# Expert layer: every expert over every token, or tokens sorted into 23 slot tiles with gathered weights

**Trace summary.** The page is one execution under the profiler, slowest core; times in us unless marked ns, Lnnn a source line. Parts: engine busy times, 40 slices in busy tenths (PEclk is TensorE's granted clock), DMA queues, the critical chain, the costliest instruction groups (busy, mean ns, idle before and its releaser), DMA issues. The chain is left out here.

```text
span 1265.6 us, 14552 instructions
## 1 busy us (share of the span) xinstructions
PE 1111.3 (88%) x5639; PEld 679.4 (54%) x5654; DVE 601.8 (48%) x1269; ACT 394.3 (31%) x630; POOL 65.2 (5%) x82
## 2 busy tenths in 40 slices
PE   1799999998599999999587647899769999999997
PEld 0333333333366666667233315655537888888886
DVE  4222222222524535534569975989943433334443
ACT  1100000001365654435387721334332222222210
POOL 2200000000200000000000362000000000000000
PEclk9899999999789999999798977799879999999998
DMA  7999999942601110000100004000010111111001
GB/s 294 414 405 399 392 394 391 400 201 105 259 8 67 60 75 1 1 1 2 61 1 1 1 0 184 1 1 1 1 50 1 50 50 50 50 50 51 1 1 66
DMA packets 18339, 143.62 MB, mean 113 GB/s; under 512 B 3439, under 2 KB 3439, under 8 KB 11488
## 3 DMA queue, kind: packets, MB, share of 16 engines
q1 hardware_dynamic: 17136, 142.52, 28.5%
q10 hardware_dynamic: 1136, 0.18, 0.1%
HBM read 140.46 MB, written 2.10 MB: 113 GB/s over the span
## 5 line engine op out<-in xcount | busy, mean ns | idle before, releaser
L1740 DVE TENSOR_TENSOR f_hl<-f_hp,f_hh 128x512 fp32r<-128x512 f32 x36 | 24.9, 692 | 163.4 <-ACT f_hh L1778 163.4
L608 PE MATMUL a_en<-a_ctT,a_xnT 128*64 128x512 f32 x384 | 90.3, 613 | 8.4 <-ACT a_xnT L544 8.4
L1769 ACT ACTIVATE f_sa<-f_a 128x512 f32<-128x512 f32 x36 | 21.6, 599 | 233.4 <-PE f_a L1791 233.4
L651 PE MATMUL a_out<-a_ctx,a_a 128*64 128x512 f32 (+1 forms) x416 | 91.1, 594 | 0.0
L808 DVE TENSOR_REDUCE b_nmax<-b_sc 128x1 f32<-128x512 f32 x64 | 44.2, 691 | 69.4 <-PE b_sc L917 69.4
L935 PEld LDWEIGHTS b_av<-b_vT,b_wT 128*128 128x128 f32 x512 | 62.8, 193 | 22.6 <-ACT b_wT L861 18.7
L935 PE MATMUL b_av<-b_vT,b_wT 128*128 128x64 f32 x512 | 71.2, 283 | 0.0
L854 ACT ACTIVATE b_wts<-b_sc,b_nmax 128x512 f32<-128x512 f32 x64 | 44.0, 687 | 63.0 <-DVE b_nmax L808 63.0
L651 PEld LDWEIGHTS a_out<-a_ctx,a_a 128*64 128x64 f32 (+1 forms) x416 | 29.2, 137 | 61.5 <-issue 61.5
L1791 PE MATMUL f_y<-exp_wh,f_hh 128*128 128x512 f32 x144 | 58.8, 409 | 3.6 <-DVE X L1728 3.0
L638 PE MATMUL a_wsb<-a_ctx,a_wz 128*32 128x512 f32 (+1 forms) x416 | 57.9, 596 | 0.8 <-ACT a_wrow_out L561 0.8
(11 more groups left out here) (311 smaller groups left out, 2056.8 us busy)
## 6 DMA issues: line engine op xcount, KB each, us to landing
a_ctT<-in_ctxT SPq DMA_DIRECT2D x24, 2048.0 KB, 17.4
a_ctx<-in_ctx SPq DMA_DIRECT2D x16, 3072.0 KB
exp_raw<-in_m SPq DMA_DIRECT2D x27, 512.0 KB, 4.8
b_tern_raw<-in_f SPq DMA_DIRECT2D x4, 2048.0 KB, 8.0
a_ctL<-in_ctxL SPq DMA_DIRECT2D x8, 260.0 KB, 18.2
a_ctx<-in_ctx SPq DMA_DIRECT2D x16, 130.0 KB
X<-in_x SPq DMA_DIRECT2D x2, 1024.0 KB, 11.0
e_wqkv<-in_wqkv SPq DMA_DIRECT2D x1, 1536.0 KB, 6.6
```

Of the source, the lines that this page charges most:

```text
L608: last = nc.tensor.matmul(en[h * T:(h + 1) * T, 512 * c:512 * c + chunk_cols(c)], xnT[:, k, b * T:(b + 1) * T], moving(p, h, c, k), start= ...
L651: last = nc.tensor.matmul(out[h * T:(h + 1) * T, :], a2[0:rows, i, h * T:(h + 1) * T], ctx[0:rows, (2 * p + h) % CS, i, :], start=(i == 0) ...
L1740: V.tensor_tensor(hl[:, j % 2, c, :], hp[:, u % 2, :], hh[:, j % 2, c, :].bitcast(F32), ALU.subtract)\
L1769: A.activation(sa[:, u % 2, :], pa[u % 2][:], ACT.Silu).then_inc(s_sa, 1)
```

**Old kernel.**

| what | value |
|---|---|
| median of 3 runs | 1267.44 us |
| the profiled execution, its own time | 1267.32 us |
| its span | 1265.6 us |
| TensorE busy in the span | 88% |
| VectorE, ScalarE, GpSimd busy | 48%, 31%, 5% |
| mean granted TensorE clock | 0.943 |
| phase f: first instruction, first expert matmul, last matmul ended | 933.6, 948.67, 1261.4 us |
| 930 to 1266 us: TensorE, VectorE, ScalarE, GpSimd busy | 318.4, 138.8, 72.0, 0 us |
| the same stretch: granted clock, DMA | 0.96, 40 GB/s |

**Task.**

```python
logits = xt @ gate_w.T                       # 8 experts
scores = jax.nn.softmax(logits, axis=-1)
_, idx = jax.lax.top_k(scores + gate_b, 2)
weights = jnp.take_along_axis(scores, idx, axis=1)
dw = jnp.zeros((T, E)).at[jnp.arange(T)[:, None], idx].add(weights)
h = silu(jnp.einsum('td,eid->tei', xt, W1)) * jnp.einsum('td,eid->tei', xt, W3)
y = jnp.einsum('tei,edi,te->td', h, W2, dw)
z = silu(xt @ Ws1.T) * (xt @ Ws3.T) @ Ws2.T  # shared expert, width 256 as the others
return y + z
```

**Change tried.**

`phase_f` keeps the shared expert dense. For the other eight, it ranks the (token, choice) pairs by expert, rounds each expert up to whole tiles of 128 slots, and always works through 23 tiles, the most that 2048 pairs in 8 experts can need. GpSimd scatters the normalized rows to a DRAM buffer of slots (16 indirect transfers of 128 rows of 2 KB), gathers for each tile the weights of its expert by index (128 rows of 12 KB, into a ring of three buffers), and at the end gathers two result rows per token (16 indirect transfers of 128 rows of 2 KB). A tile is loaded, transposed, split, multiplied with 128 tokens as the stationary side and 512 weight columns moving (12 matmuls up, 6 down), its h transposed in between, and its result stored to a second DRAM buffer. The weights are split anew for each tile, in three pieces of 1024 columns. The slots' buffer is zeroed in phase c by 23 stores of 256 KB. Cut to its core:

```diff
...
+NT = (2 * NP * P - NE) // P + NE
...
+    def load_shared(self, sp, w):
+        sp.dma_start(self.raw[:, 0, :], w["shared"]).then_inc(self.s_shared, 16)
...
+    def high(self, nc, act, n, c):
+        if c == 0:
+            if n == 0:
+                act.wait_ge(self.s_shared, 16)
+            else:
+                act.wait_ge(self.s_raw[n % self.RS], 16 * len(range(n, 0, -self.RS)))
+        cols = slice(c * 1024, c * 1024 + 1024)
+        nc.scalar.activation(self.wh[:, n % 2, cols], self.raw[:, n % self.RS, cols], ACT.Copy)            .then_inc(self.s_uh if c < 2 else self.s_dh, 1)
+
+    def low(self, nc, dve, n, c):
+        if c < 2:
+            dve.wait_ge(self.s_uh, 2 * n + c + 1)
+        else:
+            dve.wait_ge(self.s_dh, n + 1)
+        cols = slice(c * 1024, c * 1024 + 1024)
+        nc.vector.tensor_tensor(self.wl[:, n % 2, cols], self.raw[:, n % self.RS, cols],
+                                self.wh[:, n % 2, cols].bitcast(F32), ALU.subtract)            .then_inc(self.s_ul if c < 2 else self.s_dl, 1)
...
+            sp.wait_ge(s_zero, 1)
+            for t in range(NT):
+                sp.dma_start(x_slots[t * P:(t + 1) * P, :], zero[:]).then_inc(s_zs, 16)
+            sp.wait_ge(s_zs, 16 * NT)
...
-            for e in range(2):
-                exp.load(sp, w, e)
+            exp.load_shared(sp, w)
...
-            for e in range(2, NX):
-                exp.load(sp, w, e)
-
+            def load_tile(t):
+                if t >= 3:
+                    sp.wait_ge(s_tx, t - 2)
+                sp.dma_start(xg[:, t % 3, :], exp.xs[t * P:(t + 1) * P, :]).then_inc(s_xg[t % 3], 16)
+
+            def store_tile(t):
+                sp.wait_ge(s_yb, t + 1)
+                sp.dma_start(ys[t * P:(t + 1) * P, :], yb[:, t % 3, :]).then_inc(s_ys[t % 3], 16)
+
+            sp.wait_ge(s_scat, 16 * 2 * NP)
+            for t in range(3):
+                load_tile(t)
+            for t in range(NT):
+                if t + 3 < NT:
+                    load_tile(t + 3)
+                store_tile(t)
...
+            for lo, n in ((0, 4), (4, 2), (6, 1), (7, 1)):
+                sp.wait_ge(s_c, 2 * (lo + n))
...
+            def gather_weights(t):
+                n = t + 1
+                if n >= RS:
+                    pool.wait_ge(s_dl, n - RS + 1)
+                pool.indirect_dma_start(exp.raw[:, n % RS, :], None, w["experts"],
+                                        bass.IndirectOffsetOnAxis(ap=wix[:, t:t + 1], axis=0)).then_inc(s_raw[n % RS], 16)
+
+            pool.wait_ge(s_slot, 1)
+            for q in range(2 * NP):
+                pool.indirect_dma_start(exp.xs, bass.IndirectOffsetOnAxis(ap=slots[:, q:q + 1], axis=0),
+                                        norm.xn[:, q % NP, :], None).then_inc(s_scat, 16)
+                if q == NP - 1:
+                    pool.wait_ge(s_wix, 1)
+                    gather_weights(0)
+            for t in range(1, NT):
+                gather_weights(t)
+            for i in range(3):
+                pool.wait_ge(s_ys[i], 16 * len(range(i, NT, 3)))
+            for p in range(NP):
+                for r in range(2):
+                    q = r * NP + p
+                    pool.indirect_dma_start(yg[r][:, p, :], None, ys,
+                                            bass.IndirectOffsetOnAxis(ap=slots[:, q:q + 1], axis=0)).then_inc(s_yg[p], 16)
...
+            def place():
+                dve.wait_ge(s_rk, 1)
+                rk = py[3]
+                ch.link(V.tensor_scalar(nt[:], rk[:, 72:72 + NE], 1.0 / P, (P - 1.0) / P - 0.5 + 1.0 / (2 * P), ALU.mult, ALU.add))
+                ch.link(V.tensor_scalar(nt[:], nt[:], ROUND, ROUND, ALU.add, ALU.subtract))
+                ch.link(V.tensor_tensor_scan(end[:], one8[:], nt[:], 0.0, ALU.mult, ALU.add))
+                ch.link(V.tensor_tensor(first[:], end[:], nt[:], ALU.subtract))
+                ch.link(V.scalar_tensor_tensor(grid(slot[:]), per_expert(first[:]), float(P), grid(rk[:, 0:G]), ALU.mult, ALU.add))
+                ch.link(V.tensor_tensor(tt[:], oh[:], slot[:].rearrange("p (o g) -> p o g", o=1).to_broadcast([P, 2, G]),
+                                        ALU.mult))
+                ch.link(V.tensor_reduce(slotf[:], tt[:].rearrange("p r (a e) -> p (r a) e", e=NE), AX.X, ALU.add))
+                V.tensor_copy(slots[:], slotf[:]).then_inc(s_slot, 1)
+                ch.link(V.tensor_copy(pix[:], rk[:, G:G + 1]))
+                ch.link(V.tensor_tensor(ge[:], tix[:].rearrange("p (t o) -> p t o", o=1).to_broadcast([P, NT, NE - 1]),
+                                        end[:, 0:NE - 1].rearrange("p (o e) -> p o e", o=1).to_broadcast([P, NT, NE - 1]),
+                                        ALU.is_ge))
+                ch.link(V.tensor_reduce(te[:], ge[:], AX.X, ALU.add))
+                ch.link(V.tensor_scalar(te[:], te[:], float(P), pix[:, 0:1], ALU.mult, ALU.add))
+                V.tensor_copy(wix[:], te[:]).then_inc(s_wix, 1)
...
+            norm.vector(nc, dve)
+            dve.wait_ge(s_lt, 2)
+            for h in range(2):
+                V.tensor_copy(lgT[:, 512 * h:512 * h + 512], py[h][0:NE, :]).then_inc(s_ltc, 1)
+            gate()
+            shared_product(0)
+            place()
+            for u in range(1, NU):
+                shared_product(u)
+            add_shared(0)
+            add_shared(1)
+            for c in range(3):
+                low_weights(0, c)
+            tile_low(0)
+            tile_low(1)
+            for c in range(2):
+                low_weights(1, c)
+            for t in range(NT + 1):
+                if t >= 1:
+                    tile_h_low(t - 1)
+                if t < NT:
+                    tile_product(t)
+                if t + 2 < NT:
+                    tile_low(t + 2)
+                    for c in range(2):
+                        low_weights(t + 2, c)
+                if t + 1 < NT:
+                    low_weights(t + 1, 2)
+            for p in range(NP):
+                dve.wait_ge(s_yg[p], 32)
+                for r in range(2):
+                    q = r * NP + p
+                    if r == 1:
+                        dve.wait_ge(s_c, 2 * p + 1)
+                    V.scalar_tensor_tensor(g.X[:, p, :], yg[r][:, p, :], ch_w[:, q:q + 1], g.X[:, p, :], ALU.mult, ALU.add)\
+                        .then_inc(s_c, 1)
...
+            def tile_y(t):
+                act.wait_ge(s_ty, t + 1)
+                if t >= 3:
+                    act.wait_ge(s_ys[t % 3], 16 * (t // 3))
+                A.activation(yb[:, t % 3, :], py[t % 2][:], ACT.Copy).then_inc(s_yb, 1)
...
+            for c in range(3):
+                high_weights(0, c)
+            tile_high(0)
+            tile_high(1)
+            for c in range(2):
+                high_weights(1, c)
+            for t in range(NT + 1):
+                if t >= 1:
+                    tile_h_high(t - 1)
+                if t < NT:
+                    tile_silu(t)
+                if t + 2 < NT:
+                    tile_high(t + 2)
+                    for c in range(2):
+                        high_weights(t + 2, c)
+                if t >= 1:
+                    tile_y(t - 1)
+                if t + 1 < NT:
+                    high_weights(t + 1, 2)
...
+            def transpose_tile(t):
+                pe.wait_ge(s_xg[t % 3], 16 * (t // 3 + 1))
+                if t >= 2:
+                    pe.wait_ge(s_xl, t - 1)
+                else:
+                    pe.wait_ge(s_sa, NU)
+                for k in range(KC):
+                    last = nc.tensor.transpose(pa[t % 2][:, k * P:(k + 1) * P], xg[:, t % 3, k * P:(k + 1) * P], g.ident[:])
+                last.then_inc(s_tx, 1)
...
+            def up(t, half):
+                if half == 0:
+                    pe.wait_ge(s_xl, t + 1)
+                    if t >= 2:
+                        pe.wait_ge(s_thp, t - 1)
+                    else:
+                        pe.wait_ge(s_hp, NU)
+                pe.wait_ge(s_ul, 2 * (t + 1) + half + 1)
+                parts = []
+                for k in range(2 * half, 2 * half + 2):
+                    cols = slice(k * 512, k * 512 + 512)
+                    parts.append((xh[:, t % 2, k, :], xl[:, t % 2, k, :], wh[:, (t + 1) % 2, cols], wl[:, (t + 1) % 2, cols]))
+                last = product(pb[t % 2][:], parts, start=(half == 0), stop=(half == 1))
+                if half == 1:
+                    last.then_inc(s_u, 1)
...
+            def down(t):
+                pe.wait_ge(s_thl, t + 1)
+                pe.wait_ge(s_dl, t + 2)
+                if t >= 2:
+                    pe.wait_ge(s_yb, t - 1)
+                else:
+                    pe.wait_ge(s_x, NP)
+                parts = []
+                for c in range(IC):
+                    c0 = 2 * KC * 256 + c * D
+                    parts.append((hh[:, t % 2, c, 0:P], hl[:, t % 2, c, 0:P],
```

(241 more changed lines are left out.)

124 lines of the change are left out of this document (39 added, 85 removed).

**After the run.** The edit saved 3.2% of the run time.

The change makes the kernel faster: 1228.38 us median (1221.29 to 1233.49, 4 runs) against 1269.27 us for the kernel before on the same chip, a ratio of 0.9677 with a 95% interval of 0.9607 to 0.9746. That is inside the range, 33 us above the likeliest case.

The account below looks back on a forecast made before the run. The prediction took three near-equal limits (TensorE, splits, transfers) and a short weight ring to bound the tiles: loop start 1000 + 168 for tiles + 27 behind = 1195 us, range 1160 to 1240 with 8 chances in 10.

Parts of the forecast that it names:

- the forecast had 5.4: TensorE's work per slot tile: 18 matmuls 4.1 us, plus six 128x128 transposes at 0.22 us, together 5.4 us.
- 7.3 us a tile: Tile loop: the time taken for each of 23 tiles, from three near-equal limits and the weight ring.
- three near-equal limits: Each tile: TensorE 5.4 us, VectorE and ScalarE some 4.8 each in a chain, transfers 5 us at 400 GB/s.
- a ring of weight buffers: Tile loop: the ring lets a weight gather go only about 1.3 tiles ahead, part of the 7.3 us a tile.
- 168: The whole tile loop: 23 tiles at 7.3 us, 168 us in all.
- the forecast had 33: Shared expert's products, ahead of the loop: two halves left dense, 33 us.
- the 56 us: Ahead of the loop: gate, ranks and shared expert end near 990 us, 16 scatters partly beside them.
- the 10 us for loads and splits: Just before the loop: tile loads and first splits bring its start from near 990 to about 1000 us.
- 27 us for the last store, 16 gathers and the adds in series: Behind the loop: 27 us in series, an estimate without a row, as no indirect transfer was in the trace.
- The way to the other side: Indirect transfers cost GpSimd 3 us, not about 1: tile 10 us, tail 45, total 1295 us; slower had chance 0.04.
- The other rival: Tile loop: waits bring the slower clock, 4.41 us per twelve matmuls; total near 1240 us; no chance of its own.
- Zeroing the slots: Phase c: zeroing the slots, 6 MB, lies beside compute; no time was added for it.

**Why the prediction was right in direction and short in size.**

**The main cause.** The kernel is faster because TensorE's routed work shrank: sixteen half-experts of 72 matmuls, 16.5 us each and 265 us in all, became 23 tiles of 18 matmuls and six transposes. With the waits for transfers taken away (tokens' loads ahead of the results' stores and only 1 KB of each weight row gathered), the loop ran at 5.26 us a tile, TensorE busy for 106.9 of 116.0 us; that is 4.9 us a tile, where the forecast had 5.4. (Its 0.22 us for a transpose was read from the row of the weight loads; in the loop four transposes in a row took 0.66 us.) The smaller work alone would be worth 265 - 23 x 5.3, some 143 us. The phase gained 43.2. By the traces the other 100 us are 57 us of a tile loop that waits for transfers, the filling of its first tile included (179.3 us against 23 x 5.3), 14 us of waiting for the scatters and the first tokens ahead of it, and 28 us more than before behind it (32.5 against 4.2). Against the forecast of 1195 us the profiled span of 1229.0 is 34.0 us longer: 6.6 us ahead of the expert phase, 10.6 on the way to the loop, 11.3 in the loop and 5.5 behind it.

**The tile loop.** The forecast took 7.3 us a tile, for three near-equal limits (TensorE, the splits, 5 us of transfers) and a ring of weight buffers that lets a gather go little ahead. Measured were 7.46 us. The size was nearly right and the reason was not, so the near hit is luck: the step that failed was to look at the ring and not at the order of SyncE's queue. There the load of the tokens stands behind a store that waits for a finished result, so that load (3.6 us), transposes, splits, eviction and store follow each other in a closed chain. With the stores put three places later and nothing else changed, the period fell to 6.52 us and the kernel took 1209.12 us. Then the named ring does set the pace: gather, split, next gather, 13.0 us for two tiles; with 1 KB rows as well it was 5.26 us. By the chain of waits both are closed chains of latencies, one of the queue's order and one of the weight buffers, and the volume of the transfers enters through their landing times. Whether a fourth weight buffer would open the second chain at full volume was not tried. In steady tiles the miss was small, 0.16 us x 22; the loop's 179.3 us against 168 come for the most part from its first tile, which took 14.5 us from its transposes to its evicted result.

**The way to the loop.** The forecast let gate, ranks and shared expert end 56 us after the phase's start, with the scatters partly beside them, and the loop begin at 66, after tile loads and first splits. Measured were 63.2 and 77.0 us. So 6.8 of the 10.6 us lie ahead of the shared expert's end: its first product came only after 24.1 us, with the gate's logits ahead of it, and its products took 39.1 us where the forecast had 33. The other 3.8 us lie in the loads. From 980.0 us on the scatters, with one gather among them, followed each other at 1.27 us (0.96 us of GpSimd and 0.30 us between), and the last landed at 1003.5 us, when TensorE had just ended the shared expert. The load of the second tile, issued then, took 13.25 us, since two weight gathers of 1.5 MB were issued next to it; with gathers of 128 KB no load took over 3.5 us. Both terms were mis-sized: the 56 us, and the 10 us for loads and splits, where waiting for the loads alone took 13.8.

**Behind the loop.** Forecast 27 us for the last store, 16 gathers and the adds in series; measured 32.5. Along the chain of waits the last store lands in 2.0 us, 17.4 us lie between the starts of the first and the fourteenth gather, the landing of that one takes 5.8, and adds and the output's store follow. The forecast gave no parts, so which of them it took too small is open. Its kind was right: with eight of the sixteen gathers left out the end was 9.1 us shorter.

**The way to the other side.** Indirect transfers of 3 us each would have made the kernel slower. The scatters cost 1.27 us each in series, the gathers behind the loop 1.33, so this did not come. The other rival, a slower clock in the tiles' waits, for which the forecast had 1240 us, did come in part: the granted clock of the loop was 0.88, against 0.98 in the dense products. What it cost by itself was not tested.

**The gathers' time.** The Trainium skill ("DMA: Bandwidth & Descriptors", section "Anatomy of one DMA — SWDGE (gpsimd) path") fits one transfer issued by GpSimd as 2.0 us plus its bytes at 436 GB/s, by which 1.5 MB would take an estimated 5.6 us and 128 KB 2.3. The traces give a median of 7.5 us and 2.7 us from issue to landing: the small one agrees roughly, and the large one had loads and stores beside it, with no run that takes it alone. The measured number is the one that entered the chain.

**Zeroing the slots.** The 23 stores of zeros in phase c cost nothing that the trace shows, as forecast: phases c and e begin 6.5 and 6.6 us later than before, and phase f 6.6. No run ties these 6.6 us to the change: 5.4 of them are there at the end of phase a, and in the four other runs, whose code ahead of the expert phase is the same, that phase began between 933.9 and 943.2 us, against 933.6 before and 940.2 after the change.

**What to carry to other kernels.**

When a dense stage is replaced by a sparse one, sum the work that goes, and then draw every closed chain of the new loop: buffer, transfer, split, result, store, and the order of the queue that issues them. A load that stands in program order behind a store inherits the wait of that store, however many buffers it has; put stores as many places later as there are buffers (three here). What is computed from the data (ranks, scatters, gathers) has little work to hide behind at the ends of the stage: price each transfer in series, with its landing, and set the sum against the work that does run beside it, here the shared expert.

**What the runs showed of the hardware that was not expected.**

A load of 256 KB took 13.25 us to land beside two gathers of 1.5 MB, although they were issued by another engine; with gathers of 128 KB in their place the loads took 2.6 to 3.5 us.

TensorE's granted clock was lower in the loops that wait. It was 0.88 in the kernel after, 0.94 with the stores behind the loads, 0.98 with small gathers and 1.00 with both. In one turn of the kernel after, behind a wait of 2.57 us for the tokens, it was 0.50, the lower of its two levels, from 1084.7 to 1087.7 us, and 1.00 from 1088.1 on. The loop's total of waiting does not order the four: TensorE was idle for 40, 29, 32 and 9 us of these windows. With small gathers the weights are mostly zeros, and no run separates that from the shorter waits. The windows' rows (length, busy time and count of each engine, clock, DMA share, GB/s) of the first and the last of these:

```profile
1031.00:1196.00 165.00, 125.11 (x506) 94.96 (x504) 100.72 (x123) 94.14 (x144) 16.87 (x18) 0.88 0.70 246
```

```profile
1021.00:1137.00 116.00, 106.87 (x504) 83.63 (x503) 98.56 (x122) 93.95 (x144) 17.01 (x18) 1.00 0.32 107
```

The same work of 22 tiles kept TensorE busy for 125.1 us in the one and 106.9 us in the other.

While GpSimd zeroed two weight buffers at the phase's start (in the runs with small gathers), a VectorE instruction on 128x8 elements took 1.97 us instead of 0.17, and the slots were ready 3.3 us later.
